# Eight pairs normalised on GpSimd and turned through DRAM, output tiles on VectorE, first gate and up chunks regrouped around the last attention

### What does this kernel compute?

```python
def _layernorm(x, axis=-1, eps=1e-05):
    m = jnp.mean(x, axis=axis, keepdims=True); v = jnp.var(x, axis=axis, keepdims=True)
    return (x - m) / jnp.sqrt(v + eps)
def attn(x, Wq, bq, Wk, bk, Wv, bv):            # x is [16, 256, 128]
    Q, K, V = (jnp.einsum('bsd,ed->bse', x, W) + b for W, b in ((Wq, bq), (Wk, bk), (Wv, bv)))
    scores = jnp.einsum('bse,bte->bst', Q, K) / x.shape[-1] ** 0.5
    return jnp.einsum('bst,bte->bse', _softmax(scores), V)
def ffn(x, w_gate, w_up, w_down):               # int32 weights times 1/127, 384 hidden units
    h = _silu(jnp.einsum('bsd,hd->bsh', x, wg)) * jnp.einsum('bsd,hd->bsh', x, wu)
    return jnp.einsum('bsh,dh->bsd', h, wd)
x = x + _layernorm(attn(_layernorm(x), ...))
x = x + _layernorm(ffn(_layernorm(x), ...))
```

### What was edited?

All eight pairs are now turned through DRAM, in four slots (`TURN_SLOTS`). GpSimd normalises them, in halves behind its steps of phase A from step 8 on, and behind the powers in phase B; VectorE keeps only the block transposes, which now stand one pair further ahead. `transpose_xn2`, `scale_y` and GpSimd's add are gone; VectorE makes all output tiles. The gate and up weights are prepared at steps 3, 5, 7, 9, 11 instead of 8 to 12. In the seam VectorE copies the last `pT` and the second `xn2T_hi`, ScalarE's early load of the Silu table is gone, and chunk 2 of pair 0 uses `bank_t` and `bank_p`, its two halves placed around the last attention.

```diff
-    TURNED = 2
+    TURN_SLOTS = 4
...
-        W_STEPS = [NB - 8 + n for n in range(5)]
+        W_STEPS = [3, 5, 7, 9, 11]
...
+        def gate_up_banks(m, c, par):
+            return (bank_t, bank_p) if isinstance(m, int) and (m, c) == (0, 2) else (bank_g[par], bank_u[par])
... sync
-            turn_blocks(2, 0)
-            turn_blocks(3, 1)
+            for m in range(6):
+                turn_blocks(m, m % 2)
             for m in range(NM):
-                if m + 4 < NM:
-                    turn_blocks(m + 4, m % 2)
                 store(m, m % 2)
+                if m + 6 < NM:
+                    turn_blocks(m + 6, m % 2)
... gpsimd
+            def normalise2(m, tiles_of_step=range(FK)):
+                if not runs(m, NM):
+                    return
+                if 0 in tiles_of_step:
+                    pool.wait_ge(x1_done, (m + 1) * GB + FREE)
+                    pool.wait_ge(ln2_ready, (m + 1) * GB)
+                    if m >= 3:
+                        pool.wait_ge(blocks_ready, m - 2)
+                for k in tiles_of_step:
+                    t = m * FK + k
+                    last = nc.gpsimd.tensor_scalar(xn2[:, m % 3, k], x1_sb[:, t], neg_mean[:, t:t + 1], rstd2[:, t:t + 1],
+                                                   ALU.add, ALU.mult)
+                if FK - 1 in tiles_of_step:
+                    last.then_inc(xn2_ready, 1)
...
-                if added_tiles(m):
-                    pool.wait_ge(y_scaled, m + 1)
-                    nc.gpsimd.tensor_tensor(y_out[:, m % 3, J:FK], y_out[:, m % 3, J:FK], x1_sb[:, m * FK + J:(m + 1) * FK],
-                                            ALU.add).then_inc(y_added, 1)
+            def step_b(m, u):
+                powers(m - 2, u)
+                normalise2(m + 3)
...
+                m, half = divmod(i - 8, 2)
+                if m >= 0:
+                    normalise2(m, range(half * J, (half + 1) * J))
... scalar, seam
-                mean_squares(A_END - 2, 1)
                 pT_out(A_END - 1, 0)
+                mean_squares(A_END - 2, 1)
                 exponentials(A_END, 1)
-                nc.scalar.activation(table_load[:, 1:2], minus_half[:, 0:1], ACT.Silu)
-                pT_out(A_END, 1)
                 silu_chunk(0, 0, 0)
-                xn2T_hi_out(1, 1)
... vector
+                if i in (A_END - 5, A_END - 3):
+                    transpose_blocks((i - A_END + 5) // 2, (i - A_END + 5) // 2)
...
             def step_b(m, u):
-                normalise2(m + 2, u)
-                transpose_blocks(m + 2, u)
                 hidden_chunk(m, 0, u, (u * HC + 0) % 2)
                 hidden_chunk(m, 1, u, (u * HC + 1) % 2)
                 xn2T_lo_out(m + 1, 1 - u)
                 residual2(m - 2, u)
                 hidden_chunk(m, 2, u, (u * HC + 2) % 2)
+                transpose_blocks(m + 3, 1 - u)
... vector, seam
-                normalise2(0, 0)
...
-                normalise2(1, 1)
+                transpose_blocks(2, 0)
+                second_xn2T_hi_out()
                 residual1(A_END - 2, 1)
-                normalise2(2, 0)
-                transpose_blocks(2, 0)
+                last_pT_out()
+                xn2T_lo_out(1, 1)
                 hidden_chunk(0, 0, 0, 0)
-                xn2T_lo_out(1, 1)
                 hidden_chunk(0, 1, 0, 1)
                 hidden_chunk(0, 2, 0, 0)
-                normalise2(3, 1)
-                transpose_blocks(3, 1)
                 hidden_chunk(1, 0, 1, 1)
                 residual1(A_END - 1, 0)
                 hidden_chunk(1, 1, 1, 0)
+                transpose_blocks(3, 1)
                 xn2T_lo_out(2, 0)
                 residual1(A_END, 1)
                 hidden_chunk(1, 2, 1, 1)
+                transpose_blocks(4, 0)
... tensor, seam
-                transpose_xn2(0, 0)
                 attend(A_END - 2, 1)
                 scores(A_END, 1)
...
                 attend(A_END - 1, 0)
+                pe.wait_ge(cv_ready, NB)
+                gate_up(0, 1, 0, 1, exact_hi, banks=(0,))
                 transpose_probs(A_END, 1)
-                pe.wait_ge(cv_ready, NB)
-                gate_up(0, 1, 0, 1, exact_hi)
-                transpose_xn2(1, 1)
+                gate_up(0, 1, 0, 1, exact_hi, banks=(1,))
+                gate_up(0, 2, 0, 0, exact_hi, banks=(0,))
                 attend(A_END, 1)
-                gate_up(0, 2, 0, 0, exact_hi)
+                gate_up(0, 2, 0, 0, exact_hi, banks=(1,))
                 step_b(1, 1, exact_hi)
```

More of the change, by code:

```diff
@@ L122, in sandwich_block @@
         xn2_blocks = sb("xn2_blocks", [P, 2, D // Q, FK, Q])
-        xn2T_all = sb("xn2T_all", [D, 2, FT])
+        xn2T_all = sb("xn2T_all", [D, TURN_SLOTS, FT])
         xn2T = [sb("xn2T_hi", [D, 2, FT], F32R), sb("xn2T_lo", [D, 2, FT], F32R)]
@@ L208, in sandwich_block @@
         xn2_ready = sem("xn2_ready")
-        xn2_turned_ready = sem("xn2_turned_ready")
         first_tile_ready = sem("first_tile_ready")
@@ L212, in sandwich_block @@
         blocks_stored = sem("blocks_stored")
[L213 to L216, removed]
+        xn2T_landed = [sem(f"xn2T_landed{n}") for n in range(TURN_SLOTS)]
         xn2T_hi = sem("xn2T_hi")
@@ L230, in sandwich_block @@
         FREE = 2
-        W_STEPS = [NB - 8 + n for n in range(5)]
+        W_STEPS = [3, 5, 7, 9, 11]
         A_END = NB - 1
-        assert W_STEPS[-1] == A_END - 3 and A_END % 2
+        assert A_END % 2
         def run_phase_a(eng, step_a, first, after=None):
@@ L288, in halves @@
             return [range(0, FK)]
-        def added_tiles(m):
-            return range(J, FK) if m < NM - 2 else range(0)
         def parts_before(m):
@@ L298, in xn2T_source @@
         def xn2T_source(m, u):
-            if m < TURNED:
-                return bank_t[:]
-            return xn2T_all[:, u].rearrange("d (b k e) -> d k b e", b=P // Q, k=FK)
+            return xn2T_all[:, m % TURN_SLOTS].rearrange("d (b k e) -> d k b e", b=P // Q, k=FK)
         def xn2T_split(n, m, u):
-            if m < TURNED:
-                return xn2T[n][:, u]
             return xn2T[n][:, u].rearrange("d (k b e) -> d k b e", b=P // Q, k=FK)
+        def gate_up_banks(m, c, par):
+            return (bank_t, bank_p) if isinstance(m, int) and (m, c) == (0, 2) else (bank_g[par], bank_u[par])
         def y_tile(m, u, k):
@@ L358, in turn_blocks @@
             def turn_blocks(m, u):
-                sp.wait_ge(blocks_ready, m - TURNED + 1)
-                rows = xn2_rows[m - TURNED]
+                sp.wait_ge(blocks_ready, m + 1)
+                rows = xn2_rows[m]
                 sp.dma_start(rows, xn2_blocks[:, u].rearrange("p c k e -> p (c k e)")).then_inc(blocks_stored, 16)
[L363 to L367, removed]
+                sp.wait_ge(blocks_stored, (m + 1) * 16)
+                if m >= TURN_SLOTS:
+                    sp.wait_ge(xn2T_ready, m - TURN_SLOTS + 1)
+                sp.dma_start(xn2T_all[:, m % TURN_SLOTS].rearrange("d (b f) -> d b f", b=P // Q),
+                             rows.rearrange("(b q) (c f) -> (q c) b f", b=P // Q, c=D // Q)).then_inc(xn2T_landed[m % TURN_SLOTS], 16)
             def store(m, u):
-                if added_tiles(m):
-                    sp.wait_ge(y_added, m + 1)
                 for n, part in enumerate(halves(m)):
@@ L467, in step_a, with powers @@
                     nc.gpsimd.tensor_copy(rstd2[:, tiles(i - 3)], rstd_all[:, v, LN2]).then_inc(ln2_ready, 1)
-            def step_b(m, u):
-                m = m - 2
+            def normalise2(m, tiles_of_step=range(FK)):
[12 more added lines that the diff above has]
+                    last.then_inc(xn2_ready, 1)
+            def powers(m, u):
                 if not runs(m, NM):
@@ L480, in step_b, with after_step_a @@
                     nc.gpsimd.tensor_tensor(rs_y[:, u, at], ve_y[:, u, at], minus_half[:, at], ALU.pow).then_inc(rs_y_ready, 1)
-                if added_tiles(m):
-                    pool.wait_ge(y_scaled, m + 1)
-                    nc.gpsimd.tensor_tensor(y_out[:, m % 3, J:FK], y_out[:, m % 3, J:FK], x1_sb[:, m * FK + J:(m + 1) * FK],
-                                            ALU.add).then_inc(y_added, 1)
-            def cast_ffn_weight(i):
-                if i in (3, 5):
+            def step_b(m, u):
+                powers(m - 2, u)
+                normalise2(m + 3)
+            def after_step_a(i):
+                if i in (2, 4):
                     pool.wait_ge(wgu_loaded, 16)
-                    nc.gpsimd.tensor_copy(wguT[0][:, i // 5], wguT_int[:, i // 5]).then_inc(w_hi, 1)
-                if i == 7:
+                    nc.gpsimd.tensor_copy(wguT[0][:, i // 4], wguT_int[:, i // 4]).then_inc(w_hi, 1)
+                if i == 6:
                     pool.wait_ge(wd_loaded, 16)
                     nc.gpsimd.tensor_copy(wdT_f[:], wdT_int[:]).then_inc(wd_cast, 1)
-            run_phase_a(pool, step_a, -5, after=cast_ffn_weight)
+                m, half = divmod(i - 8, 2)
+                if m >= 0:
```

(51 more changed lines are left out.)

### What did one profiled run look like?

How to read it: one execution, slowest core, us unless ns; L and a number is a source line. 1 busy time by engine, 2 the same in 40 slices (tenths; PEclk the granted TensorE clock), 3 DMA queues, 4 the chain that set the end, 5 groups by cost and what they waited for, 6 DMA issues and landing times.

```text
span 109.9 us, 2453 instructions
## 1 busy us (share of the span) xinstructions
PE 103.5 (94%) x689; PEld 93.4 (85%) x689; DVE 89.7 (82%) x289; ACT 84.6 (77%) x321; POOL 56.8 (52%) x125
## 2 busy tenths in 40 slices
PE   6889999999999999999999999999999999999950
PEld 6868799999999999999997769999999999988940
DVE  0588997689989899999989989999999993736271
ACT  5533769899999999998989999877676767676540
POOL 4265456675867778544326108782424242424680
PEclk9999999999999999999999999999999999999999
DMA  1899600306733050300000034323535353202053
GB/s 54 244 341 380 246 3 7 88 11 87 271 12 92 1 95 4 70 25 3 6 0 0 0 118 158 98 108 95 191 98 194 101 191 95 96 5 91 15 173 111
DMA packets 10991, 10.93 MB, mean 99 GB/s; under 512 B 1505, under 2 KB 9057, under 8 KB 10977
## 3 DMA queue, kind: packets, MB, share of 16 engines
q1 hardware_dynamic: 10688, 10.50, 31.7%
q10 hardware_dynamic: 288, 0.26, 0.7%
HBM read 7.08 MB, written 3.68 MB: 98 GB/s over the span
## 4 chain that ended last, share of the span: by engine, by line
PE 79%; DVE 7%; POOL 3%; DMA 3%; ACT 3%; issue 1%; SPq 1%; POOLq 0%
PE bank_o L1148 11%; PE bank_p L1203 9%; PE bank_o L1203 7%; PE bank_q L1105 7%; PE bank_k L1124 6%; PE bank_v L1111 6%; PE bank_s L1124 6%; PE bank_p L1137 6%; PE bank_q L1185 5%; PE bank_k L1185 5%; PE bank_v L1185 5%; PE bank_s L1185 4%; DMA x_sb<-in_L_attn_x 3%; POOL rs_y L480 2%; DVE xn L894 2%; PE bank_t L1094 2%
## 5 line engine op out<-in xcount | busy, mean ns | idle before, releaser
L462 POOL TENSOR_TENSOR rstd_all<-var_all,minus_half 128x4 f32<-128x4 f32 (+1 forms) x24 | 22.6, 942 | 7.7 <-ACT square_o L534 3.9
L1148 PE MATMUL bank_o<-cv,pT 128*128 128x129 f32 x128 | 17.9, 282 | 0.0
L1148 PEld LDWEIGHTS bank_o<-cv,pT 128*128 128x128 f32 x128 | 15.5, 191 | 0.7 <-ACT pT L572 0.7
L545 ACT ACTIVATE square_x<-x_sb,neg_mean 128x128 f32<-128x128 f32 x32 | 12.6, 402 | 0.5 <-DVE x_sb L852 0.5
L1203 PEld LDWEIGHTS bank_o<-wdT,hid 128*128 128x128 f32 x96 | 11.8, 192 | 0.6
L572 ACT ACTIVATE pT<-bank_p 128x512 f32<-128x512 f32 x16 | 9.6, 597 | 3.1 <-PE bank_p L1137 3.0
L1203 PE MATMUL bank_o<-wdT,hid 128*128 128x128 f32 x96 | 11.8, 275 | 0.0
L483 POOL TENSOR_TENSOR y_out<-y_out,x_sb 128x256 f32<-128x256 f32 x6 | 4.4, 729 | 13.8 <-ACT y_out L615 13.8
L1203 PEld LDWEIGHTS bank_p<-wdT,hid 128*128 128x128 f32 x84 | 10.5, 191 | 0.6
L923 DVE SCALAR_TENSOR_TENSOR hid<-silu_g,bank_s 128x512 f32<-128x512 f32 x12 | 8.1, 678 | 3.3 <-ACT silu_g L624 3.2
L923 DVE SCALAR_TENSOR_TENSOR hid<-silu_g,bank_k 128x512 f32<-128x512 f32 x12 | 8.2, 684 | 3.1 <-ACT silu_g L624 3.1
(11 more groups left out here) (131 smaller groups left out, 277.4 us busy)
## 6 DMA issues: line engine op xcount, KB each, us to landing
x_sb<-in_L_attn_x SPq DMA_DIRECT2D x3, 512.0 KB, 6.5
xn_rows<-xn_blocks SPq DMA_DIRECT2D x6, 256.0 KB, 2.0
xn2T_all<-xn_rows SPq DMA_DIRECT2D x6, 256.0 KB, 2.7
out_x<-y_out SPq DMA_DIRECT2D x6, 256.0 KB, 2.1
rstd_bc<-rstd_rows SPq DMA_DIRECT2D x5, 256.0 KB, 3.8
xT_sb<-in_L_attn_xT SPq DMA_DIRECT2D x2, 512.0 KB, 6.6
wguT_int<-in_L_ffn_w_gate_upT SPq DMA_DIRECT2D x1, 384.0 KB, 7.8
out_x<-y_out SPq DMA_DIRECT2D x3, 128.0 KB, 2.0
```

The source lines that it names most:

```text
L462: nc.gpsimd.tensor_tensor(rstd, var, minus_half[:, 0:var.shape[1]], ALU.pow).then_inc(rstd_ready, 1)
L545: last = nc.scalar.activation(square_x[:, u, j:j + 1], x1_sb[:, t, :], ACT.Square, bias=neg_mean[:, t], accum_out=ssq_x[:, u, j:j + 1])
L1148: last = nc.tensor.matmul(bank_o[u][:, j * (D + 1):(j + 1) * (D + 1)], pT[:, u, t, j * P:(j + 1) * P], cv[:, u, t, 1:D + 2], start=(t == 0 ...
```

### What were the times without the change?

| what | value |
|---|---|
| median of 3 runs | 111.88 us (111.85 to 112.11) |
| the profiled execution | 111.74 us, its span 109.9 us |
| busy, share of the span | PE 103.5 us (94%), DVE 89.7 (82%), ACT 84.6 (77%), POOL 56.8 (52%) |
| PE busy in 44 to 56, 56 to 64 and 64 to 70 us | 12.00 of 12, 7.83 of 8, 5.92 of 6 us |
| PE busy in 70 to 94 us | 24.00 of 24 us |
| DVE busy in 60 to 64 and 76 to 82 us | 3.95 of 4, 5.82 of 6 us |
| PE busy in 101 to 110 us | 4.88 of 9 us |

### What did the forecast say?

TensorE was taken to bound the kernel; 0.8 to 1.1 us gained in the seam and at most 0.1 us lost in the end were summed to 0.9 to 1.1 us less, 110.8 us, 8 times in 10 between 110.0 and 111.8.

### Did it help?

The edit cost 0.96% of the run time.

The changed kernel took 112.94 us (median of 11 runs, 112.38 to 114.57) beside 111.97 us for the kernel before: a ratio of 1.0096 (95% interval 1.0079 to 1.0113), about 1.1 us slower. The forecast was 110.8 us. The slowest run of each kernel here, of the 17 further runs of the kernel before and of the last experiment (114.9 us) was in a slower state; the medians include it and the ratios leave it out. The profiled execution has a span of 111.1 us instead of 109.9 us.

The account below looks back on a forecast made before the run.

Parts of the forecast that it names:

- TensorE is the limit in both phases, so only its own work, its gaps and the end count: Whole kernel: TensorE busy 24.00 of 24 us (70 to 94 us) and 12.00 of 12 before the seam.
- The seam gains 0.8 to 1.1 us from eight transposes gone and a shorter queue on VectorE: Seam: first chunk of pair 1 starts 0.8 to 1.1 us earlier, through 0.88 us of transposes and gaps of 0.21 and 0.32.
- A tile on GpSimd costs 0.3 to 0.5 us: Phase A: each normalised tile estimated at 0.3 to 0.5 us, since a two-input add of 256 elements takes 0.73 us.
- Two tiles a step fit GpSimd's idle time: Phase A: GpSimd takes two tiles a step, at 0.3 to 0.5 us each, within its idle time.
- A gain in the seam carries through phase B: Behind the seam: the sum of 0.9 to 1.1 us names no loss of the seam's gain in phase B.
- VectorE's new output tiles are paid for by the normalisations that it gives up: VectorE: the output tiles it takes over are paid for by normalisations given up, three of about 1.2 us in the seam.
- At most 0.1 us in the end: Kernel's end: GpSimd's three powers, 1.73 us, start from the same matmuls, so at most 0.1 us more.
- The sum of 0.9 to 1.1 us: Whole kernel: 0.9 to 1.1 us less, giving 110.8 us, with a 0.76 chance of faster.
- The strongest way to the other side: Phase A: tiles over 1 us or VectorE slowed; eight last steps wait 0.15 us each, costing 1.2 us, 112.2 us.

Follow-up runs that it names:

- the last experiment: The changed kernel with VectorE's block transpose of pair 4 moved behind hidden chunk 1 of pair 2, GpSimd untouched: 113.05 us, ratio 1.0112 to the kernel before.

### Why was the prediction wrong?

The forecast was 110.8 us, 0.9 to 1.1 us faster; the change made the kernel about 1.1 us slower, 112.94 beside 111.97 us. **The main cause is GpSimd's queue at the end of attention.** From 64.0 to 81.3 us it worked back to back. Its power for the output of pair 0 (the inverse root of the variance) ended at 76.0 us although its input was there at 70.8 us, and its tiles of pair 4 ended at 71.7 us. Through VectorE, which waits in order for both, TensorE stood still for 1.2 and 1.4 us. Leaving out two tiles that GpSimd normalises twice in that stretch, 0.85 us of its work, gave 111.80 us, as fast as the kernel before. With those two tiles left out, GpSimd normalising two steps earlier and VectorE transposing pair 3 earlier, and the rest of the work on the same engines, the kernel took 110.80 us, and TensorE had no gap from 64 to 88 us. That this meets the forecast is chance: the seam gained more than was forecast, and phase A lost about 0.3 us, which was put at nothing.

Point by point:

- *TensorE is the limit in both phases, so only its own work, its gaps and the end count.* Right. The pace of attention did not change (18.99 us from the attention at 33.19 us to the one at 52.18 us before, 18.99 us after), and the 1.2 us by which the span grew are found in TensorE's starts (the last matmuls 1.30 us later).
- *The seam gains 0.8 to 1.1 us from eight transposes gone and a shorter queue on VectorE.* Right in mechanism, too small: the first chunk of pair 1 starts 1.38 us earlier, and the first chunk of pair 2 1.51 us.
- *A tile on GpSimd costs 0.3 to 0.5 us.* Right where nothing holds it up: 0.44 us, two in 0.89 us. The mean of all 34 is 0.51 us, as some were held up by VectorE (last section).
- *Two tiles a step fit GpSimd's idle time.* **This is the step that failed.** It holds where attention paces GpSimd's steps, one in 3.15 us, of which GpSimd worked about 1.5 us in the kernel before. At the end of attention nothing paces the steps: four of them follow as fast as their inputs come, and each grew from about 1.7 to 2.5 us. That put the first power of the next phase from 72.95 us in the kernel before to 74.46 us in a kernel that wanted it about 1.5 us earlier. The sum put this at nothing.
- *The repeated half pair.* The forecast did not see that the schedule normalises the first two tiles of pair 5 twice. Leaving that out alone was worth about 1.1 us (111.80 instead of 112.94 us), the whole loss against the kernel before; the gain that was forecast was still missing.
- *A gain in the seam carries through phase B*, as the sum takes for granted. It does not: starting 1.4 us earlier also means that pair 3, turned through DRAM, is wanted 1.4 us earlier. With the repeat left out and GpSimd normalising two steps earlier, but the transpose of pair 3 left where it was, the kernel took 112.35 us; with that transpose moved ahead 110.80 us.
- *VectorE's new output tiles are paid for by the normalisations that it gives up.* Right: in the kernel at 110.80 us it makes them all and is busy 4.1 to 4.5 of 6 us.
- *At most 0.1 us in the end.* Right: the last matmuls start 1.30 us later, the span is 1.2 us longer.
- *The sum of 0.9 to 1.1 us.* Its own terms, 0.8 to 1.1 us in the seam less at most 0.1 us in the end, add up to 0.7 to 1.1 us, so 110.8 us stood at their favourable edge. Against a miss of 2.1 us this is small.
- The strongest way to the other side that was named, waits of 0.15 us for GpSimd's power in the last eight steps of phase A, from tiles of over 1 us or a slowed VectorE, was not the one that came: phase A kept its pace. A late GpSimd was thus on the list, but looked for in the part of the kernel where it has room.

That the place of VectorE's late block transpose in its queue was not the cause is shown by moving that transpose behind the work it held up, with GpSimd left alone: 113.05 us, and TensorE resumed at 77.82 instead of 77.83 us. The kernel at 110.80 us still pays about 0.3 us in phase A, where two tiles meet the step with the power for sequences far ahead; a schedule that avoids both was not tried. Nor was the slower landing of pair 3 in the changed kernel (4.0 us from issue to landing, against a median of 2.9 us) taken apart. A store of the next pair is issued during it, but that is not the main reason: with the block transpose of pair 4 moved back, that store was issued only 0.1 us before the landing, which still took 3.65 us.

### What carries over to other kernels?

When work is moved to an idle engine, do not read its idle share from the steady part: walk its queue through the stretch where two phases meet, count what stands in front of the first thing that the next phase needs from it, and look there for steps that are no longer paced by anything. A wait removed from a second engine's queue gives nothing while the first engine's lateness stands behind it, so find the item whose end time does not move. And when a stretch is made faster, list what its successors load from afar: their deadlines move forward by the same amount.

### What did the runs show of the hardware?

A GpSimd instruction that starts together with, or during, a subtraction of VectorE whose two inputs both lie in SBUF (`xn2T_lo`, about 0.7 us) is held up until that subtraction is over. GpSimd's power of 128x4 takes 1.01 us in the other rows shown here and took 1.56 us in the changed kernel, where it started in the same instant as such a subtraction (74.46 us for both). With the two repeated tiles left out it started 0.77 us ahead of the subtraction and took 1.01 us. With the block transpose of pair 4 moved, the short sum ahead of the power met the subtraction instead; it took 0.71 instead of 0.20 us, as that kernel's timeline shows:

```profile
74.17 0.69 DVE L899 TENSOR_TENSOR xn2T_lo<-xn2T_all,xn2T_hi 128x512 fp32r<-128x512 f32 x1 [0.79 <-ACT xn2T_hi L612]
74.21 0.71 POOL L483 TENSOR_TENSOR ve_y<-ms_y,eps_col 128x4 f32<-128x4 f32 x1
```

Two normalised tiles, 0.89 us elsewhere, took 1.40 us beside one, in the timeline of the changed kernel:

```profile
61.18 1.40 POOL L470 TENSOR_SCALAR xn<-x_sb,neg_mean,rstd 128x128 f32<-128x128 f32 x2
61.22 0.68 DVE L899 TENSOR_TENSOR xn2T_lo<-xn2T_all,xn2T_hi 128x512 fp32r<-128x512 f32 x1
```

The Trainium skill, "SBUF — State Buffer", section "Who interferes with whom", says that a VectorE instruction with two inputs in SBUF contends with a GpSimd instruction that reads SBUF, and that the later one is blocked and not slowed in proportion. The trace agrees: the 0.5 us added is most of one subtraction (0.68 us), on a short instruction and on a long one alike. GpSimd's row at 61.18 us starts 0.04 us ahead and is still the one held up. The forecast asked whether GpSimd would slow VectorE, but not the reverse; the reverse put 0.55 us right onto the late power. No run takes this overlap away by itself.
